# A grouped-convolution and expert FFN kernel: its tail in another order, with the PSUM banks dealt anew

## The chip, the cores and the metric

One core of one Trainium2 chip runs the whole program. The time is the device time of one execution in microseconds (us); less is better. TensorE (PE) multiplies, VectorE (DVE) and ScalarE (ACT) read PSUM and compute elementwise, GpSimd (POOL) issues the indirect DMAs, SyncE (SP) issues the plain ones.

## The reference, cut to what matters

```python
def reference(x, cond_128, ...):                     # x (64, 32, 512), cond_128 (64, 128)
    x = x + _L0_ffn_ref(_L0_cond_ref(x, cond_128, ...), ...)
    x = x + _L1_ffn_ref(_L1_cond_ref(x, cond_128, weight, c_weight, side), up, down, perm)
    return x
# _L1_cond: grouped 1-d convolution over the 512 columns (4 groups of 8 channels, 9 taps, pad 4)
#           plus a bias made from cond_128
# _L1_ffn:  t = t[:, perm]                           # the columns in another order
#           t = gelu(einsum('bhd,hdm->bhm', t, up))  # 16 heads, 32 -> 128
#           t = einsum('bhm,hmd->bhd', t, down)      # 128 -> 32
#           t = t[:, unperm]                         # and back
```

The first layer (a mixing by sample, a product with W_org and eight low-rank experts) makes `x1`; the second is the convolution of x1, its columns permuted, an up product, GELU, a down product, the columns put back, and x1 added.

## The kernel before, in words

The 64 samples are worked in 8 chunks (`NCH`) of 8 samples; a chunk has two groups g of 4 samples, 128 tokens (rows of samples and channels) each. The 512 columns lie as 4 phases r of 128. Every product is float32; where one side is exact (a 0/1 matrix), the other is split in a rounded high part and the rest, two float32r products.

For chunks 0 to 6 the second layer runs behind the first, one and two chunks late. Its permutation goes through memory: SP stores z (convolved x1) to a table, POOL gathers rows of it by `perm` into `gat`; after up_fill (PE, all banks `ps_up`), gelu (ACT, `act[:, f]`), down_fill (PE, bank `ps_dn`) and out_tiles (ACT copies the bank to `oT`) POOL scatters `oT` with an accumulating indirect DMA onto the output, where SP has stored x1 already. A chunk's down product has two halves f, with two tiles t (128 rows) each, so a chunk has four gathers and four scatters. Each scatter waits for the copy of its half.

The tail is the last chunk (7) with the rest of chunk 6. For chunk 7 the permutation is a product with a 0/1 matrix, so nothing goes through memory. Its steps, for each group g, with their engine and lines:

- conv_last (PE, 1026): convolution of x1p, into two banks; waits for the four transfers of x1p (`phases`, SP, 256, line 262), which start when the x1 sum of the group (DVE, 665) is done.
- bias_last (DVE, 701) adds the bias; turn_z_last (PE, 1044) turns the result; high_last (ACT, 487) and low_last (DVE, 711) split it.
- pick_last (PE, 1060): two halves f, the product with the pick matrix; picked_last (DVE, 716) adds high and low into `gat`.
- turn_x1_last (PE, 1055) and x1_out (ACT, 457): x1 turned, for the last addition.
- up_last (PE, 1074), gelu_last (ACT, 492), down_last (PE, 1087), out_high (ACT, 498) and out_low (DVE, 723): the heads, and the split of their output.
- place_last (PE, 1099): the product that puts the columns back, into two banks; full_last (DVE, 728): x1 and both parts added, in two halves of the columns; SP then stores the group (350).

Each engine works through its own list in the order in which the program writes it; semaphores hold it back where data or a bank isn't free. So what a wait holds back is everything behind it in that list. The eight PSUM banks are `ps_a[0:2]`, `ps_b`, `ps_up[0:4]` and `ps_dn`; `banks_c`, `banks_z`, ... (224 to 230) deal them to the steps of the tail.

At the end of the program every engine has a drain and then semaphore instructions (line 63 in the trace, the helper that opens the block); SP first waits for all stores and scatters.

Of the kernel before, what the change touches and what calls it, by code (L numbers as in the profile page):

```python
# [7 lines left out]
ALU = mybir.AluOpType  # L8
# [7 lines left out]
P = 128  # L16
# [3 lines left out]
H, DH, MH = 16, 32, 128  # L20
# [38 lines left out]
def adaln_ffn(nc, x, pack_a, pack_b, wK, Wt, down, up, upf, idx, out):  # L59
# [3 lines left out]
    with ctx:  # L63
# [161 lines left out]
        banks_z = [ps_b, ps_dn]  # L225
        banks_x = ps_up[2:4]
        banks_p = [ps_a, [ps_b, ps_a[0]]]
        banks_up = [ps_up, [ps_a[1], ps_dn, ps_b, ps_a[0]]]
        banks_d = ps_up[0:2]
        banks_o = [ps_up[2:4], ps_a]  # L230
# [205 lines left out]
        def _(sc):  # L436
# [44 lines left out]
            def out_tiles(j, f):  # L481
                sc.wait_ge(s_dn, NF * j + f + 1)
                for t in range(TPF * f, TPF * f + TPF):
                    before(sc, s_so[t], 16 * j)
                sc.copy(oT[:, TPF * f:TPF * f + TPF, :].rearrange("p t n -> p (t n)"), ps_dn[:, :]).then_inc(s_oe, 1)  # L485
# [6 lines left out]
            def gelu_last(g):  # L492
                sc.wait_ge(s_lu, g + 1)
                sc.wait_ge(s_dn, NF * (NCH - 2) + g + 1)
                for q in range(HPT):
                    sc.activation(act[:, g, q, :], banks_up[g][q][:, :], ACT.Gelu).then_inc(s_la, 1)
# [77 lines left out]
            for f in range(NF):  # L574
                out_tiles(NCH - 2, f)
            high_last(0)
            x1_out(NCH - 1, 0, banks_x)
            high_last(1)
            x1_out(NCH - 1, 1, banks_x)
            gelu_last(0)  # L580
            out_high(0)
            gelu_last(1)
            out_high(1)


        @block.vector
        def _(ve):
# [140 lines left out]
            def full_last(g):  # L728
                for f in range(2):
                    rows = slice(2 * f, 2 * f + 2)  # L730
                    cols = slice(P * g, P * g + P)
                    ve.wait_ge(s_lq, 2 * g + f + 1)
                    ve.wait_ge(s_xe, NG * (NCH - 1) + g + 1)
                    both = parts(banks_o[g][f])
                    ve.tensor_tensor(z[:, rows, cols], both[:, 0], x1T[:, rows, cols], ALU.add).then_inc(s_lv, 1)
                    ve.wait_ge(s_lv, 2 * g + f + 1)
                    ve.tensor_tensor(z[:, rows, cols], both[:, 1], z[:, rows, cols], ALU.add).then_inc(s_lf, 1)
# [143 lines left out]
            full_last(0)  # L881
            out_low(1)
            full_last(1)
# [3 lines left out]
        def _(pe):  # L887
# [129 lines left out]
            def down_fill(j, f):  # L1017
# [4 lines left out]
                for t in range(TPF * f, TPF * f + TPF):  # L1022
                    last = down_tile(t, ps_dn, TN * (t % TPF))
# [20 lines left out]
            def turn_z_last(g):  # L1044

                pe.wait_ge(s_lb, 2 * (g + 1))
                if g == 0:
                    pe.wait_ge(s_x1, NG * NCH)
                else:
                    pe.wait_ge(s_oe, NF * (NCH - 1))  # L1050
# [4 lines left out]
            def turn_x1_last(g):  # L1055

                pe.wait_ge(s_ga, HPT * NF * (NCH - 1))
                turn_group(banks_x[g], g)

            def pick_last(g, f):  # L1060

                if g == 0:
                    pe.wait_ge(s_lb, 2)
                    pe.wait_ge(s_pk, HT + PH)
                else:
                    pe.wait_ge(s_lg, NF)
# [7 lines left out]
            def up_last(g):  # L1074

                pe.wait_ge(s_lg, NF * (g + 1))
                if g == 0:
                    pe.wait_ge(s_xe, NG * NCH)
                    pe.wait_ge(s_lb, 2 * NG)
                for t in range(HT):  # L1080
                    for q in range(HPT):
                        rows = slice(DH * q, DH * q + DH)
                        last = mm(banks_up[g][q][:, P * t:P * t + P], upf_s[rows, t, :],
# [3 lines left out]
            def down_last(g):  # L1087

                for pair in range(2):
                    pe.wait_ge(s_la, HPT * g + 2 * pair + 2)  # L1090
                    for t in range(HT):
                        for q in range(2 * pair, 2 * pair + 2):
                            h = HPT * t + q
                            last = mm(banks_d[g][DH * q:DH * q + DH, P * t:P * t + P],  # L1094
                                      Bp("dn")[:, DH * h:DH * h + DH], act[:, g, q, P * t:P * t + P],
                                      start=True, stop=True)
                last.then_inc(s_ld, 1)

            def place_last(g):
# [227 lines left out]
```

## Time and profile before

| | us |
|---|---|
| median of 3 runs | 271.69 |
| their lowest and highest | 270.02, 271.87 |
| the profiled execution's own time | 272.93 |
| its span, first to last instruction | 271.1 |
| PE busy in the span | 261.1 |
| ACT, DVE, POOL busy | 115.1, 110.9, 76.1 |

All times of the trace are counted from the start of the span of this one execution. A timeline row is start, duration, engine, line, operation, tiles, shape, count, and in brackets the idle time of the engine ahead of it with what ended it. A matmul of float32 shows as two records. PE's groups overlap at their edges, since a record runs from its entry to its modelled end.

### The profile page before, as it was taken

Reading aid. Unit: us, or ns where it says so; the run is one execution under the profiler, and the core shown is the slowest. Engines: PE = TensorE matmul, PEld = TensorE weight load, DVE = VectorE, ACT = ScalarE, POOL = GpSimd, SP = SyncE. Lnnn points to the kernel's source line nnn. Section 1 sums busy time; section 2 is a strip of 40 time slices with the busy share of each in tenths; the row PEclk is TensorE's granted clock in tenths of the full one; section 3 lists DMA queues with packets and bytes.
Section 4 is the critical chain, followed back from the end, with each engine's and each line's share of the span. In section 5 each row is a group of like instructions: output and inputs, shape, how many; then the busy total and the mean of one; then the engine's idle time right before and its main releaser. Section 6 shows DMA issues by size and latency. Waiting matters only on the chain.

```text
span 271.1 us, 5514 instructions
## 1 busy us (share of the span) xinstructions
PE 261.1 (96%) x2064; PEld 199.4 (74%) x2064; DVE 110.9 (41%) x234; ACT 115.1 (42%) x204; POOL 76.1 (28%) x69
## 2 busy tenths in 40 slices
PE   6999999999999999999999999999999999999873
PEld 4869887778866878587858776888668785866862
DVE  6655585446335542325330733163325423113442
ACT  4433503131652276225733384428522762235440
POOL 4000000006040552137131814073405521365400
PEclk9999999999999999999999999999999999999999
DMA  6951382317142654356434546174526523564502
GB/s 185 292 225 37 89 204 58 97 77 189 26 120 45 201 87 118 37 175 123 129 39 140 141 67 116 77 193 59 116 48 196 85 44 36 175 124 74 58 15 65
DMA packets 31904, 29.70 MB, mean 110 GB/s; under 512 B 5258, under 2 KB 27146, under 8 KB 31890
## 3 DMA queue, kind: packets, MB, share of 16 engines
q1 hardware_dynamic: 26514, 22.16, 27.4%
q0 software_dynamic: 5376, 7.34, 17.1%
q8 instruction: 9, 0.15, 0.2%
q14 instruction: 5, 0.04, 0.0%
HBM read 13.50 MB, written 11.80 MB: 93 GB/s over the span
## 4 chain that ended last, share of the span: by engine, by line
PE 87%; issue 5%; DVE 2%; DMA 2%; ACT 1%; SPq 1%; POOL 0%; POOLq 0%
PE ps_b L965 10%; PE ps_b L967 9%; PE ps_b L966 9%; PE ps_a L980 7%; PE ps_up L939 6%; PE ps_a L908 6%; PE ps_a L984 6%; PE ps_a L988 6%; PE ps_up L995 5%; PE ps_dn L1013 4%; PE ps_up L960 2%; PE ps_up L948 2%; DMA index<-in_idx 1%; PE ps_a L1070 1%; PE ps_up L1094 1%
## 5 line engine op out<-in xcount | busy, mean ns | idle before, releaser
L377 POOL DMA_INDIRECT gat<-ztab,index x28 | 27.4, 980 | 118.1 <-issue 62.5
L386 POOL DMA_INDIRECT out_t<-oT,isc x28 | 44.4, 1585 | 42.0 <-ACT oT L485 35.6
L479 ACT ACTIVATE act<-ps_up 128x512 f32<-128x512 f32 x56 | 28.9, 604 | 10.6 <-PE ps_up L995 10.5
L665 DVE TENSOR_TENSOR x<-ps_b,xr 128x512 f32<-128x512 f32 x14 | 9.7, 692 | 52.9 <-PE ps_b L967 52.9
L449 ACT CAST y_h<-yf 128x512 fp32r<-128x512 f32 x16 | 9.8, 620 | 46.4 <-DVE yf L600 24.7
L651 DVE TENSOR_TENSOR hf<-ps_a,coefT 128x512 f32<-128x512 f32 x16 | 11.0, 691 | 37.4 <-PE ps_a L988 37.3
L965 PE MATMUL ps_b<-up_h,h_h 128*128 128x512 f32 x56 | 24.1, 430 | 0.0
L965 PE MATMUL ps_b<-Wt_h,y_h 128*128 128x512 f32 x56 | 23.9, 428 | 0.0
L980 PE MATMUL ps_a<-y_h,dw_h 128*128 128x256 f32 x128 | 22.8, 302 | 0.0
L966 PE MATMUL ps_b<-up_l,h_h 128*128 128x512 f32 x56 | 22.2, 396 | 0.0
L967 PE MATMUL ps_b<-up_h,h_l 128*128 128x512 f32 x56 | 22.1, 395 | 0.0
L967 PE MATMUL ps_b<-Wt_h,y_l 128*128 128x512 f32 x56 | 22.0, 393 | 0.0
L966 PE MATMUL ps_b<-Wt_l,y_h 128*128 128x512 f32 x56 | 21.9, 390 | 0.0
L984 PE MATMUL ps_a<-y_h,dw_l 128*128 128x256 f32 x128 | 21.0, 288 | 0.0
L988 PE MATMUL ps_a<-y_l,dw_h 128*128 128x256 f32 x128 | 20.9, 286 | 0.0
L473 ACT CAST h_h<-hf 128x512 fp32r<-128x512 f32 x16 | 9.9, 619 | 25.3 <-DVE hf L651 25.3
L980 PEld LDWEIGHTS ps_a<-y_h,dw_h 128*128 128x128 f32 x128 | 18.3, 199 | 2.6 <-issue 2.0
L939 PE MATMUL ps_up<-x1p,taps 64*64 64x512 f32 x168 | 19.6, 597 | 0.0
L908 PEld LDWEIGHTS ps_a<-mixer,xs 128*128 128x128 f32 x128 | 17.2, 209 | 1.6 <-issue 0.7
L984 PEld LDWEIGHTS ps_a<-y_h,dw_l 128*128 128x128 f32 x128 | 18.2, 197 | 0.0
L988 PEld LDWEIGHTS ps_a<-y_l,dw_h 128*128 128x128 f32 x128 | 18.0, 195 | 0.0
L908 PE MATMUL ps_a<-mixer,xs 128*128 (+1 forms) x128 | 17.8, 295 | 0.2 <-DVE mixer L815 0.2
(195 smaller groups left out, 421.2 us busy)
## 6 DMA issues: line engine op xcount, KB each, us to landing
xs<-in_x SPq DMA_DIRECT2D x16, 256.0 KB, 2.9
x1p<-x SPq DMA_DIRECT2D x64, 64.0 KB, 2.2
ztab<-z SPq DMA_DIRECT2D x7, 512.0 KB, 2.6
out_t<-x1T SPq DMA_DIRECT2D x14, 256.0 KB, 2.8
stage_w<-in_down SPq DMA_DIRECT2D x2, 512.0 KB, 5.0
stage_w<-in_Wt SPq DMA_DIRECT2D x2, 512.0 KB, 7.8
act<-in_up SPq DMA_DIRECT2D x2, 512.0 KB, 9.5
mix_bias<-kern_b_tab SPq DMA_DIRECT2D x1, 768.0 KB, 6.4
```

The source lines that it names most:

```text
L377: pool.indirect_dma_start(out=gat[:, t, :], out_offset=None, in_=ztab[odd], in_offset=bass.IndirectOffsetOnAxis(ap=ig[:, t:t + 1], axis=0) ...
L386: pool.indirect_dma_start(out=out.rearrange("l (c t) -> (l c) t", t=TN), out_offset=bass.IndirectOffsetOnAxis(ap=isc[:, t:t + 1], axis=0), ...
L479: sc.activation(act[:, f, q, :], ps_up[q][:, :], ACT.Gelu).then_inc(s_ga, 1)
L908: last = mm(ps_a[g][:, P * r:P * r + P], xs[:, g, P * r:P * r + P], mixer[:, i * NG + g, :], start=True, stop=True)
L939: last = mm(ps_up[i][R * h:R * h + R, :], taps[rows, k, :, :].rearrange("p r o -> p (r o)"), x1p_half[rows, :, h, :, k:k + M], start=k == ...
L965: mm(dst, lh, rh, start=start, stop=False)
L966: mm(dst, lh, rl, start=False, stop=False)
L967: return mm(dst, ll, rh, start=False, stop=stop)
L980: mm(to, dw_h[:, r, w], y_h[:, r, :], start=r == 0, stop=False)
L984: mm(to, dw_l[:, r, w], y_h[:, r, :], start=False, stop=False)
L988: last = mm(to, dw_h[:, r, w], y_l[:, r, :], start=False, stop=r == PH - 1)
L995: last = mm(banks[q][:, at:at + TN], upf_s[rows, t, :], gat[rows, t, :], start=True, stop=True)
```

## The change

The tail gets another order on PE, ACT and DVE, and `banks_*` other banks.

- conv_last(0) comes ahead of the first half of chunk 6's down product; turn_x1_last(0) ahead of turn_z_last(0); both halves of pick_last(0) behind it and conv_last(1), and turn_z_last(1) behind them.
- On ACT high_last(0) comes ahead of out_tiles(6, 0).
- up_last(0) waits for one x1 copy instead of both; turn_x1_last(1) and x1_out(7, 1) go to the end, ahead of and beside the last place.
- Both groups use the same four banks for up, and `act[:, 0]` for their GELUs, so the second half of chunk 6's GELU stays in `act[:, 1]`; chunk 6's second down product goes behind up_last(1), into ps_a[1], its copy behind gelu_last(1), and with it two of the chunk's scatters.
- down_last goes through its four heads in turn and waits for all four GELUs at once, instead of in pairs.
- place_last and full_last are cut in two calls each; the second half of group 0 stands behind down_last(1).

```diff
--- before.py
+++ after.py
@@ -222,12 +222,12 @@
             return not isinstance(j, int) or 0 <= j < NCH
 
         banks_c = [ps_a, ps_up[0:2]]
-        banks_z = [ps_b, ps_dn]
-        banks_x = ps_up[2:4]
-        banks_p = [ps_a, [ps_b, ps_a[0]]]
-        banks_up = [ps_up, [ps_a[1], ps_dn, ps_b, ps_a[0]]]
-        banks_d = ps_up[0:2]
-        banks_o = [ps_up[2:4], ps_a]
+        banks_z = ps_a
+        banks_x = [ps_b, ps_a[0]]
+        banks_p = [ps_up[2:4], ps_up[1:3]]
+        banks_up = [ps_b, ps_a[0], ps_dn, ps_up[0]]
+        banks_d = [ps_up[3], ps_b]
+        banks_o = [ps_up[1:3], [ps_up[0], ps_dn]]
         z_parts, o_parts = [y_h, y_l], [h_h, h_l]
 
         def tokens(tile, g):
@@ -478,11 +478,11 @@
                 for q in range(HPT):
                     sc.activation(act[:, f, q, :], ps_up[q][:, :], ACT.Gelu).then_inc(s_ga, 1)
 
-            def out_tiles(j, f):
+            def out_tiles(j, f, bank=ps_dn):
                 sc.wait_ge(s_dn, NF * j + f + 1)
                 for t in range(TPF * f, TPF * f + TPF):
                     before(sc, s_so[t], 16 * j)
-                sc.copy(oT[:, TPF * f:TPF * f + TPF, :].rearrange("p t n -> p (t n)"), ps_dn[:, :]).then_inc(s_oe, 1)
+                sc.copy(oT[:, TPF * f:TPF * f + TPF, :].rearrange("p t n -> p (t n)"), bank[:, :]).then_inc(s_oe, 1)
 
             def high_last(g):
 
@@ -491,9 +491,12 @@
 
             def gelu_last(g):
                 sc.wait_ge(s_lu, g + 1)
-                sc.wait_ge(s_dn, NF * (NCH - 2) + g + 1)
+                if g == 0:
+                    sc.wait_ge(s_dn, NF * (NCH - 2) + 1)
+                else:
+                    sc.wait_ge(s_ld, 1)
                 for q in range(HPT):
-                    sc.activation(act[:, g, q, :], banks_up[g][q][:, :], ACT.Gelu).then_inc(s_la, 1)
+                    sc.activation(act[:, 0, q, :], banks_up[q][:, :], ACT.Gelu).then_inc(s_la, 1)
 
             def out_high(g):
                 sc.wait_ge(s_ld, g + 1)
@@ -571,16 +574,16 @@
                 chunk(i)
             chunk(NCH - 1, more=False)
             gelu(NCH - 2, 1)
-            for f in range(NF):
-                out_tiles(NCH - 2, f)
             high_last(0)
+            out_tiles(NCH - 2, 0)
             x1_out(NCH - 1, 0, banks_x)
             high_last(1)
-            x1_out(NCH - 1, 1, banks_x)
             gelu_last(0)
             out_high(0)
             gelu_last(1)
+            out_tiles(NCH - 2, 1, ps_a[1])
             out_high(1)
+            x1_out(NCH - 1, 1, banks_x)
 
 
         @block.vector
@@ -725,16 +728,16 @@
                 ve.tensor_tensor(o_parts[g][:, :, P:TN], banks_d[g][:, :].rearrange("p (t n) -> p t n", t=HT),
                                  o_parts[g][:, :, 0:P].bitcast(F32), ALU.subtract).then_inc(s_ol, 1)
 
-            def full_last(g):
-                for f in range(2):
-                    rows = slice(2 * f, 2 * f + 2)
-                    cols = slice(P * g, P * g + P)
-                    ve.wait_ge(s_lq, 2 * g + f + 1)
-                    ve.wait_ge(s_xe, NG * (NCH - 1) + g + 1)
-                    both = parts(banks_o[g][f])
-                    ve.tensor_tensor(z[:, rows, cols], both[:, 0], x1T[:, rows, cols], ALU.add).then_inc(s_lv, 1)
-                    ve.wait_ge(s_lv, 2 * g + f + 1)
-                    ve.tensor_tensor(z[:, rows, cols], both[:, 1], z[:, rows, cols], ALU.add).then_inc(s_lf, 1)
+            def full_last(g, f):
+
+                rows = slice(2 * f, 2 * f + 2)
+                cols = slice(P * g, P * g + P)
+                ve.wait_ge(s_lq, 2 * g + f + 1)
+                ve.wait_ge(s_xe, NG * (NCH - 1) + g + 1)
+                both = parts(banks_o[g][f])
+                ve.tensor_tensor(z[:, rows, cols], both[:, 0], x1T[:, rows, cols], ALU.add).then_inc(s_lv, 1)
+                ve.wait_ge(s_lv, 2 * g + f + 1)
+                ve.tensor_tensor(z[:, rows, cols], both[:, 1], z[:, rows, cols], ALU.add).then_inc(s_lf, 1)
 
             def count_up():
 
@@ -878,9 +881,11 @@
             low_last(1)
             picked_last(1)
             out_low(0)
-            full_last(0)
+            full_last(0, 0)
             out_low(1)
-            full_last(1)
+            full_last(0, 1)
+            for f in range(2):
+                full_last(1, f)
 
 
         @block.tensor
@@ -1014,13 +1019,13 @@
                               act[:, t // TPF, q, TN * (t % TPF):TN * (t % TPF) + TN], start=True, stop=True)
                 return last
 
-            def down_fill(j, f):
+            def down_fill(j, f, bank=ps_dn):
                 pe.wait_ge(s_ga, HPT * (NF * j + f + 1))
                 if f == 0:
                     pe.wait_ge(s_cc, NCH if j is NCH - 2 else j + 3)
                 before(pe, s_oe, NF * j + f)
                 for t in range(TPF * f, TPF * f + TPF):
-                    last = down_tile(t, ps_dn, TN * (t % TPF))
+                    last = down_tile(t, bank, TN * (t % TPF))
                 last.then_inc(s_dn, 1)
 
             def conv_last(g):
@@ -1044,26 +1049,20 @@
             def turn_z_last(g):
 
                 pe.wait_ge(s_lb, 2 * (g + 1))
-                if g == 0:
-                    pe.wait_ge(s_x1, NG * NCH)
-                else:
-                    pe.wait_ge(s_oe, NF * (NCH - 1))
                 for q in range(4):
                     last = pe.transpose(banks_z[g][:, P * q:P * q + P], zc[:, q % 2, 2 * g + q // 2, :], A("ident"))
                 last.then_inc(s_lz, 1)
 
             def turn_x1_last(g):
 
-                pe.wait_ge(s_ga, HPT * NF * (NCH - 1))
+                if g == 1:
+                    pe.wait_ge(s_la, HPT * NG)
                 turn_group(banks_x[g], g)
 
             def pick_last(g, f):
 
                 if g == 0:
-                    pe.wait_ge(s_lb, 2)
                     pe.wait_ge(s_pk, HT + PH)
-                else:
-                    pe.wait_ge(s_lg, NF)
                 pe.wait_ge(s_ll, g + 1)
                 for t in range(TPF * f, TPF * f + TPF):
                     for r in range(PH):
@@ -1075,37 +1074,35 @@
 
                 pe.wait_ge(s_lg, NF * (g + 1))
                 if g == 0:
-                    pe.wait_ge(s_xe, NG * NCH)
+                    pe.wait_ge(s_xe, NG * (NCH - 1) + 1)
+                    pe.wait_ge(s_oe, NF * (NCH - 2) + 1)
                     pe.wait_ge(s_lb, 2 * NG)
                 for t in range(HT):
                     for q in range(HPT):
                         rows = slice(DH * q, DH * q + DH)
-                        last = mm(banks_up[g][q][:, P * t:P * t + P], upf_s[rows, t, :],
+                        last = mm(banks_up[q][:, P * t:P * t + P], upf_s[rows, t, :],
                                   gat[rows, t, P * g:P * g + P], start=True, stop=True)
                 last.then_inc(s_lu, 1)
 
             def down_last(g):
 
-                for pair in range(2):
-                    pe.wait_ge(s_la, HPT * g + 2 * pair + 2)
+                pe.wait_ge(s_la, HPT * (g + 1))
+                for t in range(HT):
+                    for q in range(HPT):
+                        h = HPT * t + q
+                        last = mm(banks_d[g][DH * q:DH * q + DH, P * t:P * t + P],
+                                  Bp("dn")[:, DH * h:DH * h + DH], act[:, 0, q, P * t:P * t + P],
+                                  start=True, stop=True)
+                last.then_inc(s_ld, 1)
+
+            def place_last(g, f):
+
+                pe.wait_ge(s_ol, g + 1)
+                for r in range(2 * f, 2 * f + 2):
                     for t in range(HT):
-                        for q in range(2 * pair, 2 * pair + 2):
-                            h = HPT * t + q
-                            last = mm(banks_d[g][DH * q:DH * q + DH, P * t:P * t + P],
-                                      Bp("dn")[:, DH * h:DH * h + DH], act[:, g, q, P * t:P * t + P],
-                                      start=True, stop=True)
-                last.then_inc(s_ld, 1)
-
-            def place_last(g):
-
-                pe.wait_ge(s_la, HPT * (g + 1))
-                pe.wait_ge(s_ol, g + 1)
-                for r in range(PH):
-                    for t in range(HT):
-                        last = mm(banks_o[g][r // 2][:, TN * (r % 2):TN * (r % 2) + TN], place[:, t, P * r:P * r + P],
+                        last = mm(banks_o[g][f][:, TN * (r % 2):TN * (r % 2) + TN], place[:, t, P * r:P * r + P],
                                   o_parts[g][:, t, :], start=t == 0, stop=t == HT - 1)
-                    if r % 2:
-                        last.then_inc(s_lq, 1)
+                last.then_inc(s_lq, 1)
 
             def base_up(i, g, others=(), steps=range(2 * PH)):
 
@@ -1243,24 +1240,26 @@
                 chunk(i)
             chunk(NCH - 1, more=False)
             up_fill(NCH - 2, 1)
+            conv_last(0)
             down_fill(NCH - 2, 0)
-            conv_last(0)
-            down_fill(NCH - 2, 1)
+            turn_x1_last(0)
             turn_z_last(0)
-            turn_x1_last(0)
             conv_last(1)
-            pick_last(0, 0)
+            for f in range(NF):
+                pick_last(0, f)
             turn_z_last(1)
-            pick_last(0, 1)
-            turn_x1_last(1)
             up_last(0)
             for f in range(NF):
                 pick_last(1, f)
             down_last(0)
             up_last(1)
-            place_last(0)
+            down_fill(NCH - 2, 1, ps_a[1])
+            place_last(0, 0)
             down_last(1)
-            place_last(1)
+            place_last(0, 1)
+            turn_x1_last(1)
+            for f in range(2):
+                place_last(1, f)
 
 
 # ---- launch: one core ----
```

## Rows read from the trace of the kernel before

**Rows 1.** The page: span, and the chain that ended last by engine.
```profile
span 271.1 us, 5514 instructions
PE 87%; issue 5%; DVE 2%; DMA 2%; ACT 1%; SPq 1%; POOL 0%; POOLq 0%
```

**Rows 2.** Timeline of PE in the tail, columns as told above.
```profile
243.36 1.07 PE L1013 MATMUL ps_dn<-act,pb 128*32 128x256 f32 x16
244.37 1.53 PE L1039 MATMUL ps_a<-x1p,taps 64*64 64x256 f32 x24
246.19 1.07 PE L1013 MATMUL ps_dn<-act,pb 128*32 128x256 f32 x16 [0.30 <-ACT oT L485]
247.19 0.66 PE L1052 MATMUL ps_b<-pa,zc 128*128 128x128 f32 x4
...
248.22 1.53 PE L1039 MATMUL ps_up<-x1p,taps 64*64 64x256 f32 x24
...
253.49 1.17 PE L1083 MATMUL ps_up<-gat,upf_s 32*128 32x128 f32 x32 [0.78 <-DVE gat L719]
254.59 1.20 PE L1070 MATMUL ps_b<-y_l,pick 128*128 128x256 f32 x8
255.63 1.09 PE L1070 MATMUL ps_a<-y_l,pick 128*128 128x256 f32 x8
256.65 1.54 PE L1094 MATMUL ps_up<-act,pb 128*32 128x128 f32 x32
...
259.70 2.13 PE L1105 MATMUL ps_up<-h_h,place 128*128 128x256 f32 x16 [0.40 <-DVE h_h L725]
261.76 1.54 PE L1094 MATMUL ps_up<-act,pb 128*32 128x128 f32 x32
264.80 2.13 PE L1105 MATMUL ps_a<-h_l,place 128*128 128x256 f32 x16 [1.50 <-DVE h_l L725]
```

**Rows 3.** Timelines of ACT (first three) and DVE in the tail.
```profile
243.50 2.06 ACT L479 ACTIVATE act<-ps_up 128x512 f32<-128x512 f32 x4 [2.02 <-PE ps_up L995]
245.43 0.62 ACT L485 COPY oT<-ps_dn 128x512 f32<-128x512 f32 x1
...
252.80 0.59 ACT L461 COPY x1T<-ps_up 128x512 f32<-128x512 f32 x1 [0.85 <-PE ps_up L960]
...
242.40 0.69 DVE L665 TENSOR_TENSOR x<-ps_a,xr 128x512 f32<-128x512 f32 x1 [6.61 <-PE ps_a L967]
245.96 0.76 DVE L707 TENSOR_TENSOR zc<-ps_a,conv_bias 128x256 f32<-128x256 f32 x2 [2.87 <-PE ps_a L1039]
...
263.96 0.69 DVE L725 TENSOR_TENSOR h_l<-ps_up,h_l 128x512 fp32r<-128x512 f32 x1 [1.22 <-ACT h_l L500]
...
267.43 0.42 DVE L737 TENSOR_TENSOR z<-ps_a,z 128x256 f32<-128x256 f32 x1
```

**Rows 4.** Instructions on x1p, 243.5 to 245.55: issues (ns, first, last start), landing.
```profile
L262 SPq DMA_DIRECT2D x1p<-x x4: 543/604/612, 243.1 to 245.0; - x4
...
DMA to landing us min/median/max: 2.2/2.2/2.4
```

**Rows 5.** Scatters (timeline, then line 386), closing drains (line 63), last stores (line 350).
```profile
246.83 1.58 POOL L386 DMA_INDIRECT out_t<-oT,isc  x1 [1.33 <-ACT oT L485]
...
252.44 1.54 POOL L386 DMA_INDIRECT out_t<-oT,isc  x1 [0.30 <-issue]
...
DMA to landing us min/median/max: 3.7/3.8/4.6
...
L63 POOLq DRAIN  x1: 9672/9672/9672, 249.0 to 249.0; - x1
...
L63 DVEq DRAIN  x1: 461/461/461, 267.4 to 267.4; - x1
...
L63 SPq DRAIN  x1: 13/13/13, 270.9 to 270.9; - x1
...
L350 SPq DMA_DIRECT2D out_t<-z x2: 572/572/572, 262.8 to 267.9; - x2
```

## The prediction

> **What bounds the kernel now.** I read the page first: the chain that ended last is TensorE (PE) for 87% of the span, so only time on PE, or in the hand-overs between its groups, can be won [rows 1]. The change touches only what follows the last filler of base_up, so the second view is PE's timeline from 242.3 us on; there the reader is to look at the brackets, the idle time ahead of a group [rows 2]. There are four: 0.30 us before the second down of chunk 6, 0.78 before up_last(0), 0.40 before the first place and 1.50 before the last: 2.98 us in a stretch of some 25. The timelines of ScalarE (ACT) and VectorE (DVE) say what ends them [rows 3]. The 0.78 is put down to the reduction of `gat`, but the copy of x1T ends at 252.80 + 0.59 = 253.39 and up_last(0) starts 0.10 later: its wait on both x1 copies (line 1078) ended last. The 0.40 and 1.50 are the chain down_last, copy, subtract, place.
>
> Hand-overs, from the same rows: PE to DVE 0.06 (244.37 + 1.53 = 245.90, then 245.96), DVE to PE 0.15 (263.96 + 0.69 = 264.65, then 264.80), ACT to PE 0.10 to 0.14 (245.43 + 0.62 = 246.05, then 246.19). A PE group in another tile shape starts 0.07 before the end of the one ahead (261.76 against 259.70 + 2.13), one in the same shape 0.16 before it (255.63 against 254.59 + 1.20) [rows 2, 3].
>
> **The change part by part, on the clock of the profiled execution.**
>
> *Start.* conv_last(0) moves to 243.36, where the first down stood. Its other wait, the last x1 sum, ends at 242.40 + 0.69 = 243.09, 0.15 later 243.24: no stall. Conv 1.53 and down 1.07 end at 245.89; the two turns take the 1.03 us between 247.19 and 248.22, so PE is free at 246.85 [rows 2, 3]. Nothing is won so far by itself: the same work in another order, without the 0.30.
>
> *A wait that surfaces.* conv_last(1) needs the four transfers of x1p that line 262 issues from 243.1 to 245.0; they land 2.2 us (at most 2.4) after issue, the last at 247.2 [rows 4]. Before, conv_last(1) started at 248.22 and never saw it. Now it starts at about 247.3: 0.45 us of stall. Queued behind it on PE are both picks; they are also held by high_last and low_last (246.98 to 247.57 on ACT, to 248.28 on DVE, 248.43 for PE), so 0.3 us of the stall counts. Bounds: 0 if it lands by 246.7, 0.5 with the slowest landing shown.
>
> *Picks behind each split.* Convolution ends at 248.83; pick(0,0) and pick(0,1) start at 248.76 and end 1.20 and 2.13 later (254.59 and 255.63 + 1.09 are the rows) at 249.96 and 250.89. The reductions, 0.69 each (another 128x512 read by DVE), end at 251.64. turn_z_last(1) fits in at 250.73 to 251.39 (0.66). up_last(0) now waits for the first x1 copy alone, long done, so it starts at 251.79 instead of 253.49: 1.70 us won [rows 2, 3]. It takes 1.17, to 252.96; the picks of group 1 need low_last(1): 251.45 + 0.59, then 0.69 and 0.17 of hand-overs, 252.90, just as PE comes free at 252.89. They occupy PE to 254.96.
>
> *GELUs and down_last.* gelu_last(0) runs from 253.02 for 2.06 us, to 255.08; down_last(0) waits for all four and starts at 255.22 (before 256.65). Its new loop goes through the four column groups in turn, as down_tile does, instead of two and two. The same 16 products over the same columns took 1.07 us in down_tile and 1.54 in the old down_last [rows 2]; I take 1.07, the row with the same order, and keep 1.54 as the other end. So it ends at 256.29 and up_last(1) runs from 256.22 to 257.39 (its reductions are in at 255.92). gelu_last(1) then holds ACT from 257.45 to 259.51. PE's cover in that time: down_fill of chunk 6 (257.32 to 258.39) and place(0,0) (258.32 to 259.52). It costs nothing here; in its old place it took its 1.07 plus 0.30. down_last(1) starts at 259.65 instead of 261.76: 2.11 won. `act[:, 0]` is written twice, but down_last(0) has read it 1.16 us before gelu_last(1) begins.
>
> *End of the data.* down_last(1) ends at 260.72. Then the old chain of 1.50 us leads to the last place: 262.22, against 264.80. place(0,1) (1.04 to the next group) and turn_x1_last(1) (half of 1.03) fill PE until 262.21, so they are hidden by a hair; 0.1 more in either is paid. On ACT the copy out_tiles(6,1) ends at 260.11, before out_high(1) can begin at 260.78, and x1_out(7,1) at 262.9, before the add of 263.4: both hidden. The gain at the last place is 2.58 us. The last add ends at 267.85 - 2.58 = 265.27, SP issues the last store at 265.3 instead of 267.9, and the span ends 3.2 after that issue as before: 268.5 [rows 2, 3, 5].
>
> *What is late instead.* Two of chunk 6's four scatters now wait for out_tiles(6,1). Before, a copy ended at 246.05 and its scatter began 0.78 later; four started at a spacing of (252.44 - 246.83) / 3 = 1.87 [rows 3, 5]. The new pair starts at 260.11 + 0.78 = 260.89 and 262.76, is generated by 264.30 and lands at some 266.6 (3.8 after issue). That is ahead of the last store. But POOL's closing drain did not end with its work: it began at 249.0, took 9.67 us and so ended at 258.67, 4.69 after the last scatter (252.44 + 1.54 = 253.98); DVE's ended at 267.9, 0.05 after its last add [rows 5]. Before, nobody waited for it, since SP's came at 270.9. Now POOL's ends at 264.30 + 4.69 = 268.99, and with the closing 0.2 us (270.9 to 271.1) the span ends at 269.2, 0.7 after what the data allow. Bounds of this price: nothing after the landing (then SP decides, 268.5) and the whole 9.67 us counted from its start.
>
> **Sum.** 271.1 - 269.2 = 1.9 us off the profiled execution's 272.93, so 271.0. That execution lies 1.24 above the median of the runs, 271.69; taken off the median it is 269.8, 0.7% less.
>
> **The rivals.**
> A (forecast). POOL's drain ends the run, 269.8; from 269.4 to 270.3 by the 0.3 of the x1p wait and the scatter's spread.
> B. The drain is shorter or is not waited for: the last store ends the run, 2.6 us won, 269.1 (268.7 if the x1p wait isn't seen either). For it: no row shows anyone waiting for POOL's drain, nor what its 4.69 us are made of. Against it: the drain's end lies 2.4 us behind the landing of what it follows.
> C. The reorder does less than it says. With down_last still 1.54, gelu_last(1), the copy and the scatters come 0.47 later: a span of 269.7, 270.3. A scatter that lands after 4.6 us, the slowest of 28, adds 0.8: 271.1. Middle 270.6.
> D (the other side). The drain has a length of its own, 9.67 us from where POOL's sequencer meets it. That was at 249.0, behind the second of four scatters; now it would be met between 260.9 and 262.8, end at 270.6 to 272.5, and the span at 270.8 to 272.7: in the middle 0.65 longer than before, 272.3. It takes over the end from 4.69, and makes the kernel slower from 6.6 us behind the last scatter on (264.30 + 6.6 = 270.9). Against it: DVE's drain lasted 0.46 only because its last add ran.
> E. DVE holds up the scatters. In their new place DVE runs out_low(1) and four adds beside them (0.69 + 4 x 0.42 = 2.4 us); if POOL stood still meanwhile, the drain would end at 271.4 and the span at 271.6, so 272.2. Against it: the scatters of before ran at 1.54 to 1.58 us beside the reductions and splits of DVE [rows 5].
> The Trainium skill (SBUF — State Buffer, section "SBUF: two separate sides") warns of that: a vector instruction in a two-port mode or with two SBUF inputs locks GpSimd out of a shared port, and descriptors can't be written. It speaks against moving scatters beside more DVE work; by its letter these instructions, with one operand in PSUM, would not lock, and its price would be E's. The trace so far bears out the letter.
>
> **How the numbers follow.** Chances: A 0.45, B 0.25, C 0.18, D 0.08, E 0.04. The time is A's, 269.8. The range leaves out D and E and the outer edges of B and C: 268.7 to 271.0. About 1% is what a measurement of this kernel can tell from no change; here that is 2.7 us. Faster by over 1% (under 268.97) is half of B and the lower edge of A, 0.18; slower by over 1% (over 274.4) would need D at twice its price, 0.04; within 1%: 0.78.
>
> **What would show it.** After: conv_last(1) with an idle bracket of about 0.4 put down to x1p; up_last(0) about 1.7 earlier; down_last at 1.1 us; down_fill of chunk 6 between up_last(1) and the first place; the bracket before the last place under 0.1; POOL's drain ending after SP's last landing. The forecast is wrong if the drain ends well before 268 (B), if it ends after 270.6 (D), if a scatter takes over 2 us (E), or if down_last stays at 1.5 (C).

## The result: 0.7% less by the medians, 1.3% by the comparison

| | before | after |
|---|---|---|
| median of 20 executions each, us | 271.93 | 269.96 |
| lowest, highest | 269.96, 273.61 | 265.69, 271.1 |
| span of the profiled execution | 271.1 | 268.2 |
| from the start of the last x1 sum to the end of the span (the tail) | 28.7 | 26.9 |
| ratio after/before, 95% interval | | 0.9868 [0.9837, 0.99] |

The forecast was 269.8 us, 0.7% less. The medians stand 1.97 us apart, 0.7%. The ratio, 1.3%, is lower, because the comparison uses only executions within 1.5% of the fastest of their kernel, and that leaves out 12 of the 20 of after and none of before; the section on the prediction comes back to it.

All profiles below are of one execution each, and their tails start at different times. So tails are measured from the start of the last x1 sum on DVE: 242.40 in before [rows 3], 241.27 in after. The 1.13 us between these two lie ahead of everything that was changed.

The page of after, the span and the chain that ended last; beside [rows 1] TensorE's share is 91% instead of 87%, and time in which the engine waited for nothing that the profile shows ("issue") is 1% instead of 5%:

```profile
span 268.2 us, 5509 instructions
PE 91%; DVE 2%; DMA 2%; ACT 1%; SPq 1%; issue 1%
```

This chain runs over SP to the end and leaves POOL out; what came last is read from the closing instructions below.

The timeline of TensorE in the tail of after (the stretch of [rows 2], a selection):

```profile
242.24 1.53 PE L1044 MATMUL ps_a<-x1p,taps 64*64 64x256 f32 x24
243.69 1.07 PE L1018 MATMUL ps_dn<-act,pb 128*32 128x256 f32 x16
...
246.24 1.53 PE L1044 MATMUL ps_up<-x1p,taps 64*64 64x256 f32 x24 [0.45 <-DMA x1p<-x]
247.70 2.16 PE L1069 MATMUL ps_up<-y_h,pick 128*128 128x256 f32 x16
...
250.63 0.37 PE L1083 MATMUL ps_b<-gat,upf_s 32*128 32x128 f32 x1 [0.35 <-DVE gat L722]
...
251.74 2.14 PE L1069 MATMUL ps_up<-y_l,pick 128*128 128x256 f32 x16
254.00 1.08 PE L1093 MATMUL ps_up<-act,pb 128*32 128x128 f32 x32
...
256.11 1.07 PE L1018 MATMUL ps_a<-act,pb 128*32 128x256 f32 x16
257.11 1.21 PE L1103 MATMUL ps_up<-h_h,place 128*128 128x256 f32 x8
258.37 1.08 PE L1093 MATMUL ps_b<-act,pb 128*32 128x128 f32 x32
...
260.88 1.23 PE L1103 MATMUL ps_up<-h_l,place 128*128 128x256 f32 x8
```

The brackets of 0.30, 0.78, 0.40 and 1.50 us [rows 2] are gone; 0.45 on x1p and 0.35 on `gat` are there. down_last takes 1.08 instead of 1.54.

The timelines of the other engines in the tail of after: the copy of chunk 6's second half on ACT, the last add on DVE, the two late scatters on POOL:

```profile
258.17 0.62 ACT L485 COPY oT<-ps_a 128x512 f32<-128x512 f32 x1
...
263.56 0.42 DVE L740 TENSOR_TENSOR z<-ps_dn,z 128x256 f32<-128x256 f32 x1
...
259.55 1.55 POOL L386 DMA_INDIRECT out_t<-oT,isc  x1 [8.42 <-ACT oT L485]
261.40 1.54 POOL L386 DMA_INDIRECT out_t<-oT,isc  x1 [0.31 <-issue]
```

Line 386's two scatters there, from issue to landing:

```profile
DMA to landing us min/median/max: 3.8/4.0/4.2
```

The closing instructions of POOL and SP in after (line 63; duration in ns, then the start):

```profile
L63 POOLq EVENT_SEMAPHORE  x2: 17/17/17, 268.0 to 268.1; - x2
L63 POOLq DRAIN  x1: 8110/8110/8110, 259.8 to 259.8; - x1
...
L63 SPq DRAIN  x1: 13/13/13, 267.0 to 267.0; - x1
```

This answers [rows 5]. SP, which waits for all stores and scatters, is done at 267.0. POOL's drain ends at 259.8 + 8.11 = 267.9, and the closing semaphores follow at 268.0. In before SP's drain at 270.9 came last. So POOL now ends the run, 0.9 us behind the data.

### The profile page after: what moved, and what is told of

It is laid out like the page before. It is cut to its first block, busy times and chain, and to the rows that moved or that the text cites. A ratio compares the mean times of both kernels' runs of the same rounds, so it can differ in the third digit from the quotient of the medians.

```text
span 268.2 us, 5509 instructions
## 1 busy us (share of the span) xinstructions
PE 259.7 (97%) x2064; PEld 197.9 (74%) x2064; DVE 111.0 (41%) x234; ACT 114.9 (43%) x204; POOL 76.1 (28%) x69
## 3 DMA queue, kind: packets, MB, share of 16 engines
q1 hardware_dynamic: 26514, 22.16, 27.8%
## 4 chain that ended last, share of the span: by engine, by line
PE 91%; DVE 2%; DMA 2%; ACT 1%; SPq 1%; issue 1%
PE ps_b L970 11%; PE ps_b L972 10%; PE ps_b L971 10%; PE ps_up L944 7%; PE ps_a L985 7%; PE ps_a L913 6%; PE ps_a L989 6%; PE ps_a L993 6%; PE ps_up L1000 5%; PE ps_dn L1018 4%; PE ps_up L953 2%; PE ps_up L965 2%; ACT act L499 1%; DMA index<-in_idx 1%; PE ps_up L1103 1%; PE ps_up L906 1%
## 5 line engine op out<-in xcount | busy, mean ns | idle before, releaser
L377 POOL DMA_INDIRECT gat<-ztab,index x28 | 27.5, 980 | 117.7 <-issue 62.8
```

The lines of the kernel that those rows point to most:

```text
L377: pool.indirect_dma_start(out=gat[:, t, :], out_offset=None, in_=ztab[odd], in_offset=bass.IndirectOffsetOnAxis(ap=ig[:, t:t + 1], axis=0) ...
```

## The experiments

Theory 1 is the prediction's case A: the reorder shortens the data's way by 2.6 us, and the late scatters with POOL's drain behind them give part of it back. The rivals are B (the drain isn't waited for, the data decide), D (the drain has its own length) and C with its parts (which piece of the reorder carries the gain). All medians are us. Kernels of one group ran beside the same runs of before.

| kernel | tail | median (executions) | before beside it | ratio [95%] |
|---|---|---|---|---|
| after, again | 27.0 | 270.06 (6) | 272.27 (17) | 0.9838 [0.9785, 0.9891] |
| copy on DVE, earlier | 25.9 | 269.04 (6) | 272.27 | 0.981 [0.976, 0.9861] |
| copy on ACT, later | 28.7 | 272.02 (12) | 272.27 | 0.9996 [0.9971, 1.0022] |
| down_last in pairs | 27.5 | 269.64 (6) | 272.27 | 0.9818 [0.9748, 0.9888] |
| down_fill early | 26.4 | 269.76 (12) | 271.89 (23) | 0.9813 [0.9737, 0.9889] |
| down first, then conv_last(0) | 27.1 | 269.84 (6) | 271.89 | 0.9891 [0.981, 0.9972] |
| before, heads in turn | 28.0 | 271.24 (12) | 271.89 | 0.9994 [0.9955, 1.0033] |
| x1p from two queues | 25.5 | 269.08 (6) | 271.89 | 0.9897 [0.9825, 0.9969] |
| x1 copies early | 27.8 | 271.15 (12) | 271.64 (17) | 0.993 [0.9879, 0.998] |
| two queues, again | 25.5 | 268.76 (6) | 271.64 | none given |

The tails tell a few tenths apart, the medians hardly: the kernel of before alone ranges over 3 to 5 us here. Every tail came within some 0.2 us of what was expected; of the ratios, four missed by about 1% or more (after again, the copy on DVE, the pairs, down_fill early: all lower than expected).

### After, unaltered

> The changed kernel itself, unaltered, beside the kernel before on one chip. Theory 1: the tail saves 1.8 us (on the clock of the tail, counted from the last up_fill: 28.8 us before, 27.0 after) and everything else of a difference between two executions comes from the load stage, where the first 27 us of the two profiles differ by 0.95 us with the same code: ratio 0.993. Rival: the tail saves 3.6 us in most executions, ratio 0.987, and the profiled one was an unlucky one.

The tail is 27.0 us (268.38 - 241.34), so two profiles of the same kernel differ by 0.1. A difference of 0.1 or 0.2 in a tail below is no finding by itself. The measured ratio, 0.984, is nearer to the rival's, but its tail of 25.1 did not come; that shorter executions have the usual tail too is seen in the heads in pairs below, whose profile is of a short one.

### The second copy of chunk 6, earlier and later

Two edits of the same copy. On DVE, where it can start as soon as the bank is full, behind out_low(0):

```diff
@@ ScalarE
             gelu_last(1)
-            out_tiles(NCH - 2, 1, ps_a[1])
             out_high(1)
@@ VectorE
             out_low(0)
+            out_tiles_last(ps_a[1])     # the same copy and waits, on VectorE
             full_last(0, 0)
```

> Only the copy of chunk 6's second half moves: from ScalarE, where it queues behind gelu_last(1) (258.17 to 258.79), to VectorE behind out_low(0), where its bank is ready at 257.18. Theory 1 (POOL's closing drain, some 5.0 us after the last scatter's end, ends the run): scatters and drain 0.85 us earlier, drain at 267.1, where SP's last store ends the run too: span 267.3, 0.85 less than the changed kernel, ratio to before 0.990. Rival (the last store ends the run, the drain is only seen beside it): no change, ratio as e1.

On ACT, behind out_high(1), so that only the scatters come later:

```diff
             gelu_last(1)
-            out_tiles(NCH - 2, 1, ps_a[1])
             out_high(1)
+            out_tiles(NCH - 2, 1, ps_a[1])
```

> Only the same copy moves, on ScalarE, from ahead of out_high(1) to behind it: 260.1 instead of 258.2. No product, split or addition waits for it. Theory 1: scatters and drain 1.9 us later, drain at 269.8, span 270.1, 1.9 more than the changed kernel, so the whole gain is gone: ratio to before 1.000. Rival (the last store ends the run): at most the landing of the scatter shows, 267.5 + 0.4, span as before this edit or 0.3 more, ratio as e1. Rival (a drain of a length of its own from where POOL's sequencer meets it): no change either, since POOL meets it 1.9 later only if it follows the copy; then also 270.1, but with the same 8.1 us of drain.

The closing drains of the kernel with the copy on DVE (line 63; span 267.6):

```profile
L63 POOLq DRAIN  x1: 7830/7830/7830, 259.4 to 259.4; - x1
...
L63 SPq DRAIN  x1: 13/13/13, 267.4 to 267.4; - x1
```

The same of the kernel with the copy later (span 268.2; its last x1 sum begins at 239.53):

```profile
L63 POOLq DRAIN  x1: 8102/8102/8102, 259.9 to 259.9; - x1
...
L63 SPq DRAIN  x1: 13/13/13, 266.6 to 266.6; - x1
```

Earlier, the tail loses 1.0 us and both drains meet: POOL's ends at 259.4 + 7.83 = 267.2, SP's is met at 267.4. Later, the tail grows by 1.8 to 28.7, as long as before's: POOL's drain ends at 259.9 + 8.1 = 268.0, 28.5 behind the x1 sum, and SP is through at 266.6, 27.1 behind it. So the way copy, scatter, drain of POOL decides the end of after (A): by B, SP's 25.7 would have been the end in after. And D falls: its drain would have had one length.

That SP's end moved too, by 1.3, was not expected, since the last store is issued as early as in after (22.7 behind the x1 sum in both). Its landing is later. Line 350's two stores, from issue to landing, in this kernel:

```profile
DMA to landing us min/median/max: 2.6/3.3/3.9
```

and in after:

```profile
DMA to landing us min/median/max: 2.6/2.7/2.7
```

Here the last store is issued at 262.25, 0.8 us behind the start of the last scatter, and lands 0.55 behind it. In the kernel with the copy on DVE it is the first store that falls there, and takes 3.6; it still lands ahead of the second, so it sets nothing.

### The parts of the reorder, undone one by one

down_last in two pairs of heads again, as before:

```diff
-                pe.wait_ge(s_la, HPT * (g + 1))
-                for t in range(HT):
-                    for q in range(HPT):
+                for pair in range(2):
+                    pe.wait_ge(s_la, HPT * g + 2 * pair + 2)
+                    for t in range(HT):
+                        for q in range(2 * pair, 2 * pair + 2):
```

> Only the loop of down_last goes back to two and two head columns, with the wait for pairs of GELUs. Theory 1: down_last 1.54 instead of 1.08 us; the first holds up gelu_last(1) and so copy, scatters and drain by 0.47 us; the second is hidden beside the drain: span 0.47 more, ratio to before 0.995. Rival (both lie on the path that ends): 0.94 more, ratio 0.997. Rival (neither does): as e1.

down_fill(6, 1) ahead of conv_last(1), in the wait on x1p, and its copy behind x1_out(7, 0); turn_z_last(1) then waits for the bank. The scatters go out early again:

```diff
             turn_z_last(0)
+            down_fill(NCH - 2, 1, ps_a[1])
             conv_last(1)
@@
             up_last(1)
-            down_fill(NCH - 2, 1, ps_a[1])
             place_last(0, 0)
```

> Chunk 6's second down product and its copy go early again, into the wait of conv_last(1) for x1p (0.45 us idle there), with bank ps_a[1] and without the wait for the first copy; the rest of the new order stays. Theory 1 (scatters and POOL's drain end the run): scatters some 9 us earlier, the drain is out of the way; the product (1.0 us on PE) fills 0.45 of idle time and pushes conv_last(1) and all behind it by 0.5: SP's last store ends at 267.1 + 0.5, span 267.6 on the clock of the changed kernel's profile, 0.6 less than its 268.2; ratio to before 0.991. Rival (the down product is best hidden in the wait for the last GELUs, and the scatters are off the path): 0.5 more than the changed kernel, ratio 0.995.

The first down of chunk 6 ahead of conv_last(0) again:

```diff
-            conv_last(0)
             down_fill(NCH - 2, 0)
+            conv_last(0)
```

> Only the order of the first two groups goes back: chunk 6's first down product ahead of conv_last(0). Theory 1: PE does the same work up to the wait for x1p, which sets conv_last(1) anyway; the bias comes 1.0 us later and with it turn_z_last(0) by 0.5, high_last and low_last by 0.5, so that the first pick starts some 0.1 later: span within 0.2 of the changed kernel, ratio as e1. Rival (convolutions first is what the gain comes from): 1.0 more, ratio 0.997.

Of before, with nothing changed but down_last, as in after:

```diff
-                for pair in range(2):
-                    pe.wait_ge(s_la, HPT * g + 2 * pair + 2)
-                    for t in range(HT):
-                        for q in range(2 * pair, 2 * pair + 2):
+                pe.wait_ge(s_la, HPT * (g + 1))
+                for t in range(HT):
+                    for q in range(HPT):
```

> The kernel before with one edit: down_last goes through the four head columns in turn and waits for all four GELUs. Theory 1: 1.08 us instead of 1.54 for each, both on the path that ends the run there (POOL is long done): 0.9 less, ratio to before 0.9966. Rival (the pairs let the first half start ahead of the last GELUs): nothing for the first group, 0.4 lost in the second, ratio 1.000. As its load stage is that of before to the letter, its executions also tell whether load stages that are 2 to 4 us shorter come with any tail.

And turn_x1_last(1) with x1_out(7, 1) back ahead of up_last(0), which waits for both copies again:

```diff
                 if g == 0:
-                    pe.wait_ge(s_xe, NG * (NCH - 1) + 1)
+                    pe.wait_ge(s_xe, NG * NCH)
@@
             turn_z_last(1)
+            turn_x1_last(1)
             up_last(0)
@@
             place_last(0, 1)
-            turn_x1_last(1)
@@ ScalarE
             high_last(1)
+            x1_out(NCH - 1, 1, banks_x)
             gelu_last(0)
@@
             out_high(1)
-            x1_out(NCH - 1, 1, banks_x)
```

> The changed kernel with the second x1 turn and its copy back ahead of up_last(0), and up_last(0) waiting for both copies, as before the change. Theory 1 (the 0.78 us that the trace of before puts down to the reduction of gat was the wait for the second x1 copy): turn_x1_last(1) runs at about 250.1 to 250.7 on the changed kernel's clock, its copy queues behind high_last(1) on ScalarE and ends at 251.4, up_last(0) starts at 251.5 instead of 250.63, and everything behind it, the scatters and POOL's drain too, is 0.9 later; nothing is won back at the end, where the turn was hidden. From the last x1 sum to the end of the span 27.8 us instead of 26.9; ratio to before 0.996. Rival (gat sets the start of up_last(0), as the trace names it): 0.1 more at most, 27.0.

*In pairs:* the tail is 27.5, 0.5 longer than the mean of the two profiles of after. TensorE's timeline shows down_last's duration, the 1.54 of before:

```profile
250.38 1.54 PE L1094 MATMUL ps_up<-act,pb 128*32 128x128 f32 x32
```

*down_fill early:* the tail is 26.4. The closing drains (line 63) show that POOL's, met at 249.3 as in before, is again over long ahead of SP's:

```profile
L63 POOLq DRAIN  x1: 10513/10513/10513, 249.3 to 249.3; - x1
...
L63 SPq DRAIN  x1: 13/13/13, 267.7 to 267.7; - x1
```

It ends at 259.8. So this order takes the drain off the end, but down_fill no longer lies in the wait for the GELUs, where TensorE now stands idle:

```profile
259.08 1.08 PE L1096 MATMUL ps_b<-act,pb 128*32 128x128 f32 x32 [0.65 <-ACT act L499]
```

Half of the 1.0 us that POOL had taken goes back to TensorE, and 0.5 is won.

*Down first:* 27.1. The first place of conv_last(0) is worth 0.2 at most, since conv_last(1) starts at the same point in either order: 4.97 us behind the x1 sum in after, held by x1p, and 246.19 - 241.23 = 4.96 here, where the later bias and turn fill that wait.

*Before, heads in turn:* 0.7 off the tail instead of the 0.9 that two times 0.46 would make. The missing 0.2 is the first group's wait for all four GELUs. From TensorE's timeline, the picks of group 1 and the first down_last:

```profile
254.20 1.20 PE L1070 MATMUL ps_b<-y_l,pick 128*128 128x256 f32 x8
...
256.44 1.08 PE L1093 MATMUL ps_up<-act,pb 128*32 128x128 f32 x32
```

256.44 - 254.20 = 2.24, against 256.65 - 254.59 = 2.06 in before [rows 2], where two GELUs let the first pair start.

*x1 copies early:* 0.9 longer than after. From TensorE's and ACT's timelines, up_last(0) and the second x1 copy:

```profile
252.31 0.34 PE L1081 MATMUL ps_b<-gat,upf_s 32*128 32x128 f32 x1 [0.78 <-issue]
...
251.63 0.58 ACT L461 COPY x1T<-ps_a 128x512 f32<-128x512 f32 x1
```

The copy ends at 252.21 and up_last(0) starts 0.10 later. This is the same 0.78 that before shows put down to `gat` [rows 2]. The prediction read it as the wait on the second copy; taking that wait away or putting it back moves the tail by as much.

### x1p from two queues

The copy on DVE as above, and of the last four x1p transfers two from ACT's queue instead of SP's:

```diff
-                for b in range(BG):
+                for b in range(BG // 2 if (i is NCH - 1 and g == 1) else BG):
@@ ScalarE, behind the chunks
+            sc.wait_ge(s_x1, NG * NCH)
+            sc.wait_ge(s_xt, NG * (NCH - 1))
+            for b in range(BG // 2, BG):
+                sc.dma_start(x1p[:, BG + b, 1:1 + M],
+                             x1[C * b:C * b + C, 1, :].rearrange("c (r m) -> c r m", r=PH)
+                             ).then_inc(s_xp[BG + b], 16)
```

> On top of the copy on VectorE: two of the last four x1p transfers are issued from ScalarE's queue ahead of GELU of chunk 6, so the four are issued in 1.2 us instead of 2.4 and the last lands at about 244.8 instead of 246.0. Theory 1 (the wait for x1p surfaced and holds up conv_last(1) by 0.45 us, of which 0.3 to 0.4 count, since low_last(0) lets the picks start at 247.3 at the earliest against 247.7): span 0.4 less than with the copy on VectorE alone, the idle bracket ahead of conv_last(1) gone; ratio to before 0.988. Rival (the split chain of group 0 hides that wait): no change against the copy alone.

From the timeline, the issues on ACT's queue and conv_last(1), which no longer waits:

```profile
243.02 1.47 ACTq L579 DMA_DIRECT2D x1p<-x  x2
...
246.80 1.53 PE L1056 MATMUL ps_up<-x1p,taps 64*64 64x256 f32 x24
```

The tail is 25.47, 0.47 less than the 25.94 with the DVE copy alone: the bracket of 0.46 is gone and comes off the end. Since this version ought to beat both kernels, it was run once more:

> The version with the copy on VectorE and the x1p transfers on two queues, unaltered, for more executions. Theory 1: from the last x1 sum to the end of the span 25.5 us again, against 28.7 before and 26.9 in the changed kernel, since only the load stage varies between executions; the median over executions 2.9 us under that of before, ratio 0.989. Rival (its tail varies as much as the load stage): a tail more than 0.3 us away from 25.5.

The tail is 25.5 again. Both runs together, 12 executions, have a median of 268.76 against 271.78 for the 40 of before beside them, 1.1% less; resampling the executions gives 0.985 to 0.992. It is 3.2 us shorter than before in the tail and 1.4 to 1.6 shorter than after. By its median it lies 1.2 below after's, which is within what executions of one kernel differ.

## Why the prediction was right in its mechanism and wrong in its range and chances

**The steps.** Times from the last x1 sum, us; the predicted ones are the prediction's less 242.40, the measured ones after's less 241.27:

| | predicted | measured |
|---|---|---|
| conv_last(0) | 0.96 | 0.97 |
| conv_last(1), behind the wait on x1p | 4.9 | 4.97 |
| up_last(0) | 9.39 | 9.36 |
| down_last(0) | 12.82 | 12.73 |
| down_fill of chunk 6 | 14.92 | 14.84 |
| down_last(1) | 17.25 | 17.10 |
| last place | 19.82 | 19.61 |
| last scatter | 20.36 | 20.13 |
| end of the last add | 22.87 | 22.71 |
| end of POOL's drain | 26.59 | 26.7 |
| end of the span | 26.8 | 26.9 |

No step is off by more than 0.23 us. The wait on x1p came as told (0.45). The 1.07 of down_tile was the right size for down_last (1.08), but not, as the prediction says, a row of "the same 16 products": that row has 8 products of 256 columns (16 records), down_last 16 of 128 (32 records), as many columns in all. That they cost the same was known only afterwards. The last place had no idle bracket.

**What the gain is made of.** Before's tail is 28.7. In after the data are through 267.0 - 241.27 = 25.7 behind the x1 sum, in before 270.9 - 242.40 = 28.5: 2.8 us won. The experiments show three of its parts: the second x1 copy (0.9), the heads in turn (0.5 in after, 0.7 in before), and down_fill in the GELUs' wait (SP is through 267.7 - 241.5 = 26.2 behind the x1 sum where it is early, 0.5 more). The other 0.7 to 0.9 was not split. Then POOL takes 1.0 back.

**The drain's term** had the right sum and the wrong form. The prediction added 4.69 us to the end of the last scatter's work. In the twelve profiles of this case the distance to that end varies from 4.65 to 5.34, but the drain ends 2.34 to 2.43 behind the *landing* of the last scatter in each. In after: 261.40 + 4.2 = 265.6, and 267.9 is 2.3 later; in before 252.44 + 3.8 = 256.2, and 258.67 is 2.4 later [rows 5]. The landing was 0.4 later in after than the 3.8 that I took and the scatter 0.2 earlier; that the sum held is in part luck. Case D is refuted: the drain lasted 8.1, 7.8, 8.1 and 10.5 us in the profiles shown here and ended by the landing each time.

**Case E** did not come: the two scatters, with four adds of DVE beside them, took 1.55 and 1.54 us. The Trainium skill (SBUF — State Buffer, section "SBUF: two separate sides") lets GpSimd be locked out only by certain vector instructions, and by its letter the adds here, with an operand in PSUM, are none; the trace agrees.

**The step that failed** is the one from the sum to the range and the chances: the range "leaves out D and E and the outer edges of B and C: 268.7 to 271.0", and "Faster by over 1%" is "half of B and the lower edge of A, 0.18". Both are worked out from the cases alone, so only the tail varies in them. The term for how far executions of one kernel differ ahead of the tail was put at nothing without a reason, though the three times of before, 270.02 to 271.87, already lay 1.85 apart. It measured more than the whole gain: the executions of one kernel lie 3 to 7 us apart (after's 20 from 265.69 to 271.1), and a ratio taken from part of them moves with that. The ratio of 0.9868, on the prediction's base of 271.69, is 268.1 us (267.3 to 269.0 by its interval), below the range; the median of after, 269.96, is in it and 0.2 us from the forecast. The term for the tail held: 1.9 us forecast, 1.8 measured.

**Where that spread comes from.** The shorter executions have a lower mean granted clock on record: it is 0.992 or less in 12 of 57 of before and in 8 of 26 of after, which are the 8 shortest of after and, but for one, the shortest of before. So this doesn't belong to the tail. The profile of the heads in pairs shows one: its span is 265.4 with a tail of 27.5, so 237.9 us lie ahead of the tail, where after has 241.3. The difference shows in the load stage. TensorE's timeline there, of before:

```profile
15.25 2.08 PE L908 MATMUL ps_a<-mixer,xs 128*128 128x128 f32 x8
```

and of the heads in pairs:

```profile
14.09 1.16 PE L913 MATMUL ps_a<-mixer,xs 128*128 128x128 f32 x8
```

The same eight products of the kernel with the later copy took 2.08 us too. The table of stretches (us; busy time and count of PE, PEld, DVE, ACT, POOL; granted clock; DMA share; GB/s) has for 14 to 18 us, in before:

```profile
14.00:18.00 4.00, 4.00 (x15) 2.78 (x16) 1.33 (x3) 0.99 (x2) 0.00 (x0) 1.00 0.84 330
```

in the kernel with the later copy:

```profile
14.00:18.00 4.00, 4.00 (x16) 2.17 (x15) 3.00 (x5) 2.06 (x5) 0.00 (x0) 0.50 0.88 353
```

and in the heads in pairs:

```profile
14.00:18.00 4.00, 4.00 (x24) 2.97 (x24) 3.40 (x5) 2.98 (x6) 0.00 (x0) 0.86 0.86 347
```

Eight products take 2.08 us where the granted clock is 0.50, the lower level of 1.2 GHz, and 1.16 where it is mostly the higher, 2.4 GHz. Before's take 2.08, so it ran at the lower level, though its column reads 1.00. The trace says why: it keeps the granted clock as a list of stretches, and in before the first of them, at the higher level, starts at 26.18 us (at 24.38 in after, 5.45 in the later copy, 13.46 in the heads in pairs). Ahead of it nothing is listed, and the column reads 1.00 for want of an entry. TensorE's timeline shows the rise there, in groups of four products, in before:

```profile
25.07 1.05 PE L980 MATMUL ps_a<-y_h,dw_h 128*128 128x256 f32 x4
25.93 0.76 PE L984 MATMUL ps_a<-y_h,dw_l 128*128 128x256 f32 x4
26.52 0.64 PE L988 MATMUL ps_a<-y_l,dw_h 128*128 128x256 f32 x4
```

and 1.8 us earlier in after:

```profile
23.04 1.05 PE L989 MATMUL ps_a<-y_h,dw_l 128*128 128x256 f32 x4
23.89 0.86 PE L993 MATMUL ps_a<-y_l,dw_h 128*128 128x256 f32 x4
24.59 0.64 PE L985 MATMUL ps_a<-y_h,dw_h 128*128 128x256 f32 x4
```

In the twelve profiles the clock comes to the higher level for good between 20.3 and 26.6 us, and the last x1 sum starts 215.7 to 217.6 us behind that; so most of the 4.5 us by which the start of the tail varies goes with that moment, the 1.13 us between before and after among them. From there through TensorE's last product of the tail all twelve are at the higher level, so the tails can be compared. In the two profiles with a low mean clock (0.968 and 0.988) an early rise had put a later low stretch on the list, 8.86 to 22.51 us in the later copy and 16.88 to 20.29 in the heads in pairs; where the clock rose late, the low time isn't listed. TensorE was busy for all of the 4.00 us in each of the three rows. What decides when it comes to the higher level, the runs don't show.

Over all 77 executions of before (20 of them without a clock on record) and 26 of after the medians are 271.92 and 269.97, 2.0 apart, about what the tail explains. Among those with a mean clock above 0.992 they are 1.9 apart (45 and 18 executions), among the others 2.7 (12 and 8), too few to say that the change does more there. After had a larger share of the short ones, 8 of 26 against 12 of 57; whether by chance, the runs don't show. That part of the 1.3% stays open.

## What to carry to other kernels

When work is moved to the end of a program, also follow what its engine must finish behind it: here an indirect DMA that landed ahead of the last store still ended the run, through POOL's drain, and 1.0 us came back by letting an idle engine make its copy. Where a wait has several semaphores, work out from the timelines which of them came last; the releaser that the trace of before named was wrong, and the right one was worth 0.9 us. And before a gain is set against a threshold, look at how far executions of one kernel differ in stages that the change doesn't touch.

## What the runs showed of the hardware

- POOL's closing drain ends 2.34 to 2.43 us behind the landing of its last indirect DMA (twelve profiles), wherever the drain is met, and the program ends with it if it is last.
- A plain store issued 0.8 to 1.1 us behind the start of a scatter landed 3.4 to 3.9 us after its issue (four profiles: the late copy, the copy on DVE, both of the two queues); all other last stores, some of them 0.2 to 0.6 us behind a scatter's start, took 2.6 to 2.8.
- The same 16 products of down_last, a head each, took 1.08 us with the four column groups in turn and 1.54 in two pairs of them, in both kernels.
- A granted clock that reads 1.00 early in an execution isn't always the higher level: ahead of the first listed stretch the same products took 2.08 us, as at 0.50, against 1.16 at the higher level.
- The clock came to the higher level for good between 20.3 and 26.6 us of an execution, and the last x1 sum followed 215.7 to 217.6 us behind (twelve profiles).
